# A per-slot one-column product that resets the next PSUM bank, and single copies out of the banks

## The diff under test

A slot's product is now followed by a product of zeros of one column, into column 511 of the next window's bank, with the start flag set; the bank's place comes from the same table word by more register operations. ScalarE no longer writes zeros, and copies each bank by itself; its semaphore of copies takes the place of the one that counted free banks, so that a half turn waits until one more window has been emptied than before. The window ends are listed for every window, and the DMA of each window waits for its own copy. The idle products behind the stage go over the six banks in turn, instead of one bank.

```diff
-assert NW + CRING <= FREE_MASK
+FREED = 2 * CRING - 1
+assert NW + CRING + 1 <= FREE_MASK
+SPARE = 511
...
-                        if j % 2 == 0:
-                            sp.wait_ge(staged, g * STAGES + (j // 2 + 1))
+                        sp.wait_ge(staged, g * WPG + (FREED + j + 1))
...
-                                          float(CRING << FREE_SHIFT), ALU.add), False)
-            step(dve.tensor_single_scalar(tab_end[:], end_f[0:1, 1:].rearrange("p (w k) -> p w k", k=2)[:, :, 1], 1.0, ALU.add))
+                                          float(CRING + 1 << FREE_SHIFT), ALU.add), False)
+            step(dve.tensor_single_scalar(tab_end[:], end_f[0:1, 1:], 1.0, ALU.add))
...
-            for r in range(CRING):
-                if r % 4 == 0:
-                    pe.wait_ge(sums_read, r // 4 + 1)
-                pe.matmul(ps[:, r, :], zb, zw, start=True, stop=True).then_inc(slots_free, 1 if r < CRING - 1 else CRING)
+            pe.wait_ge(sums_read, 2)
+            pe.matmul(ps[:, 0, :], zb, zw, start=True, stop=True).then_inc(staged, FREED)
...
-            def bank_of(word, place):
-
-                bits = fresh("bank")
-                if place == HU - 1:
-                    pe.reg_alu(bits, word, LAST_SHIFT, ALU.logical_shift_right)
-                    return psf[:, ds(pe.snap(bits, donate=True, min_val=0, max_val=CRING - 1) * 512, LO)]
-                top = CRING - 1 << BANK_BITS * place
-                pe.reg_alu(bits, word, (1 << BANK_BITS) - 1 << BANK_BITS * place, ALU.bitwise_and)
-                return psf[:, ds(pe.snap(bits, donate=True, min_val=0, max_val=top) * (512 >> BANK_BITS * place), LO)]
+            def banks_of(word, place):
+
+                bank, after = fresh("bank"), fresh("after")
+                if place == 0:
+                    pe.reg_alu(bank, word, 1 << BANK_BITS, ALU.python_mod)
+                else:
+                    shift = LAST_SHIFT if place == HU - 1 else BANK_BITS * place
+                    pe.reg_alu(bank, word, shift, ALU.logical_shift_right)
+                    if place < HU - 1:
+                        pe.reg_alu(bank, bank, 1 << BANK_BITS, ALU.python_mod)
+                pe.reg_alu(after, bank, 1, ALU.add)
+                pe.reg_alu(after, after, CRING, ALU.python_mod)
+                return (psf[:, ds(pe.snap(bank, donate=True, min_val=0, max_val=CRING - 1) * 512, LO)],
+                        psf[:, ds(pe.snap(after, donate=True, min_val=0, max_val=CRING - 1) * 512 + SPARE, 1)])
...
-                        pe.wait_ge(slots_free, pe.snap(free, donate=True, min_val=1, max_val=FREE_MASK))
-                    pe.matmul(bank_of(word, u % HU), ohA[h][:, u % HU, :], ohB[h][:, u % HU, :], start=False,
+                        pe.wait_ge(staged, pe.snap(free, donate=True, min_val=1, max_val=FREE_MASK))
+                    bank, next_bank = banks_of(word, u % HU)
+                    pe.matmul(bank, ohA[h][:, u % HU, :], ohB[h][:, u % HU, :], start=False,
                               stop=True, skip_group_check=True).then_inc(pairs_done, 1)
+                    pe.matmul(next_bank, zb, zw[:, 0:1], start=True, stop=True, skip_group_check=True)
...
-            for _ in range(IDLE_MM):
-                pe.matmul(ps[:, COEF_BANK, :], zb, zw, start=True, stop=True)
+            for i in range(IDLE_MM):
+                pe.matmul(ps[:, i % CRING, :], zb, zw, start=True, stop=True)
...
-                for i in range(STAGES):
-                    act.reg_alu(pair_end, last_ends[i], MASK, ALU.bitwise_and)
-                    act.wait_ge(pairs_done, act.snap(pair_end, min_val=1, max_val=S))
-                    if not first:
-                        act.wait_ge(ct_in[i], g * 32)
-                    bank = (phase * WPG + 2 * i) % CRING
-                    act.copy(stage[:, 2 * i:2 * i + 2, :], ps[:, bank:bank + 2, 0:LO]).then_inc(staged, 1)
-                    act.wait_ge(staged, g * STAGES + (i + 1))
-                    act.copy(ps[:, bank:bank + 2, 0:LO], zeros[:].unsqueeze(1).broadcast_to([P, 2, LO])).then_inc(slots_free, 2)
+                for j in range(WPG):
+                    act.reg_alu(last_end, last_ends[j], MASK, ALU.bitwise_and)
+                    act.wait_ge(pairs_done, act.snap(last_end, min_val=1, max_val=S))
+                    if j % 2 == 0 and not first:
+                        act.wait_ge(ct_in[j // 2], g * 32)
+                    act.copy(stage[:, j, :], ps[:, (phase * WPG + j) % CRING, 0:LO]).then_inc(staged, 1)
```

More of the change, by code:

```diff
@@ L186, in build @@
         tab_count = sb("tab_count", [1, TURNS, ROW], I32)
-        tab_end = sb("tab_end", [1, NW // 2], I32)
+        tab_end = sb("tab_end", [1, NW], I32)
         dlP = sb("dlP", [P, S], F32)
@@ L381, in build @@
         rows_in = sem("rows_in")
-        slots_free = sem("slots_free")
         oh_ready = sem("oh_ready")
@@ L853, in _ @@
             peeled = -(-(H_FROM + 2 * H_TURNS + 1 - first) // HALVES)
-            assert H_FROM >= HALVES + 1 and (H_FROM + 2 * H_TURNS + 1) * U <= (TAIL_H + 1) * WPG + CRING
+            assert H_FROM >= HALVES + 1 and (H_FROM + 2 * H_TURNS) * U <= (TAIL_H + 1) * WPG + CRING - 2
             for c in range(first, first + peeled * HALVES):
@@ L1369, in window_end @@
                 return (word >> BASE) & MASK if j % 2 else word & MASK
-            last_ends = [act.alloc_register(f"last_end{i}") for i in range(STAGES)]
-            pair_end = act.alloc_register("pair_end")
+            last_ends = [act.alloc_register(f"last_end{i}") for i in range(WPG)]
+            last_end = act.alloc_register("last_end")
             def copy_windows(g, phase, first=False):
-                act.load(last_ends, tab_end[0:1, slice(0, STAGES) if first else ds(g * STAGES, STAGES)])
-                for i in range(STAGES):
-                    act.reg_alu(pair_end, last_ends[i], MASK, ALU.bitwise_and)
-                    act.wait_ge(pairs_done, act.snap(pair_end, min_val=1, max_val=S))
-                    if not first:
-                        act.wait_ge(ct_in[i], g * 32)
-                    bank = (phase * WPG + 2 * i) % CRING
-                    act.copy(stage[:, 2 * i:2 * i + 2, :], ps[:, bank:bank + 2, 0:LO]).then_inc(staged, 1)
-                    act.wait_ge(staged, g * STAGES + (i + 1))
-                    act.copy(ps[:, bank:bank + 2, 0:LO], zeros[:].unsqueeze(1).broadcast_to([P, 2, LO])).then_inc(slots_free, 2)
+                act.load(last_ends, tab_end[0:1, slice(0, WPG) if first else ds(g * WPG, WPG)])
+                for j in range(WPG):
[4 more added lines that the diff above has]
+                    act.copy(stage[:, j, :], ps[:, (phase * WPG + j) % CRING, 0:LO]).then_inc(staged, 1)
             copy_windows(0, 0, first=True)
```

## The computation

```python
h = jnp.maximum(_layernorm(x), 0.0)
row, col = src, dst
h = h @ W_in + b_in
deg = segment_sum(ones, row, N)
dis = where(deg > 0, rsqrt(maximum(deg, 1)), 0)
acc = cur = h
for _ in range(3):
    cur = segment_sum(cur[col] * (dis[row] * dis[col])[:, None], row, N)
    acc = acc + cur
x = x + (acc / 4) @ W_out + b_out
h = jnp.maximum(_layernorm(x), 0.0)
# second layer: messages by edge type, summed at dst
msg = einsum('ni,rio->nro', h, W_rel)[src, etypes] * norm
x = x + relu(segment_sum(msg, dst, N) + h_bias + h @ loop_weight)
```

## Baseline

| quantity | value |
|---|---|
| median of three runs | 965.45 us (961.57 to 965.59) |
| span of the profiled execution | 966.7 us |
| TensorE (PE) busy | 782.1 us, 81% |
| VectorE (DVE) busy | 700.6 us, 72% |
| ScalarE (ACT) busy | 375.4 us, 39% |
| GpSimd (POOL) busy | 487.1 us, 50% |

### Profiler output for the unedited kernel

One profiled execution on the slowest core, in us unless ns is written; L12 is line 12 of the kernel. 1 busy time (PEld: TensorE's weight loads), 2 busy tenths in 40 slices (PEclk: granted clock), 3 DMA queues, 4 the chain that ended last, 5 costly groups with the idle time before them and its releaser, 6 DMA issues.

```text
span 966.7 us, 27297 instructions
## 1 busy us (share of the span) xinstructions
PE 782.1 (81%) x5970; PEld 583.7 (60%) x5975; DVE 700.6 (72%) x2326; ACT 375.4 (39%) x810; POOL 487.1 (50%) x609
## 2 busy tenths in 40 slices
PE   4687667788769999996189889989888888888877
PEld 3254333345449999995167667667666666655545
DVE  7899999977735544355167777776778878878885
ACT  5654678978930000023054444433433332222100
POOL 2135433320038200101677777777777777777772
PEclk9799999977869999998589999999999999999999
DMA  4133456974420000125922112211111222211113
GB/s 126 32 93 105 126 147 154 158 147 116 114 52 2 2 1 1 34 61 152 320 56 53 53 52 53 53 52 52 54 52 52 55 52 52 54 52 52 53 53 89
DMA packets 64859, 73.38 MB, mean 76 GB/s; under 512 B 12805, under 2 KB 53180, under 8 KB 64670
## 3 DMA queue, kind: packets, MB, share of 16 engines
q1 hardware_dynamic: 48366, 37.31, 15.2%
q0 software_dynamic: 16432, 35.29, 14.2%
HBM read 43.85 MB, written 8.22 MB: 54 GB/s over the span
## 4 chain that ended last, share of the span: by engine, by line
PE 38%; DVE 22%; issue 13%; DVEq 8%; DMA 8%; POOL 7%; ACT 3%; SPq 1%; POOLq 0%; ACTq 0%
PE ps L1207 16%; PE ps L1284 13%; POOL CT L665 7%; DVE ohbuf L825 5%; DVE CT L969 5%; DMA CT<-h_dram,src_col 5%; PE ps L1110 5%; DVE CT L972 3%; DVEq L972 3%; DVE u L825 3%; PE ps L1263 2%; DVEq L128 2%; DMA CT<-stage 2%; DVEq L969 2%; DVE ohbuf L820 2%
## 5 line engine op out<-in xcount | busy, mean ns | idle before, releaser
L665 POOL DMA_INDIRECT CT<-h_dram,src_col x391 | 370.2, 947 | 125.6 <-issue 104.3
L1284 PE MATMUL ps<-CT 128*128 128x256 f32 x1180 | 302.5, 405 | 64.0 <-DVE CT L969 33.0
L1284 PEld LDWEIGHTS ps<-CT 128*128 128x128 f32 x1180 | 203.1, 191 | 157.6 <-issue 140.9
L972 DVE SCALAR_TENSOR_TENSOR CT<-ps,dlP,CT 128x256 f32<-128x256 f32 x580 | 279.7, 482 | 4.4
L969 DVE COPY CT<-CT 128x128 f32 x590 | 147.8, 250 | 123.9 <-PE ps L1284 61.9
L1444 ACT COPY CT<-ps 128x256 f32<-128x256 f32 x200 | 77.7, 388 | 305.3 <-PE ps L1284 302.0
L1110 PE MATMUL ps<-ohbuf 128*128 128x400 bf16 x395 | 105.4, 377 | 36.6 <-DVE ohbuf L825 17.0
L1207 PE MATMUL ps<-u,CT 128*128 128x192 bf16 x1250 | 105.0, 247 | 1.5 <-DVEq L934 0.9
L1207 PEld LDWEIGHTS ps<-u,CT 128*128 128x128 bf16 x1250 | 103.0, 98 | 2.8 <-DVEq L898 1.2
L1382 ACT CAST stage<-ps 128x800 bf16<-128x800 f32 x100 | 82.3, 823 | 52.1 <-PE ps L1110 48.1
L1263 PE MATMUL ps<-CT 128*128 x800 | 95.8, 278 | 6.8 <-ACT CT L1444 4.6
(11 more groups left out here) (187 smaller groups left out, 663.0 us busy)
## 6 DMA issues: line engine op xcount, KB each, us to landing
CT<-stage SPq DMA_DIRECT2D x200, 100.0 KB, 3.3
u<-types_dram POOLq DMA_DIRECT2D x49, 128.0 KB, 3.5
CT<-h_dram,src_col POOLq DMA_INDIRECT x391, 2.5
coef_dram<-coef_out POOLq DMA_DIRECT2D x49, 64.0 KB, 3.7
CT<-coef_dram SPq DMA_DIRECT2D x1, 3048.0 KB, 12.8
out<-CT SPq DMA_DIRECT2D x4, 256.0 KB
ohbuf<-x SPq DMA_DIRECT2D x3, 320.0 KB, 4.4
x_dram<-ohbuf SPq DMA_DIRECT2D x3, 320.0 KB, 2.4
```

The costliest lines, as they stand in the source:

```text
L665: pool.indirect_dma_start(out=gring[:, (j + 1) % GRING, :], out_offset=None, in_=h2_dram, in_offset=bass.IndirectOffsetOnAxis(ap=src_col[: ...
L972: dve.scalar_tensor_tensor(kpair[:, u, :, :], nodes.unsqueeze(1).broadcast_to([P, BASES, WIN]), dl, coef_flat[:, ds(tiles * -BASES + NT * ...
L1284: pe.matmul(ps[:, ds(summed.place(counts[u][0], RING), 1), 0:WIN * BASES], gpair[:, u, :], kpair[:, u, :, :].rearrange("p b d -> p (b d)") ...
```

## A guess before measuring

The prediction took VectorE to bound the counting stage up to 193 us and no engine to be full from there to 271 us; 965.5 - 9 (waits removed) + 13 (product and register work) gave about 969 us, range 951 to 986.

## Measured

Slower: a run takes 10.4% more time than it did.

The kernel takes 1065.12 us with the change (median of four runs, 1064.29 to 1065.75), against 965.52 us before in the same comparison. The ratio is 1.1038 with a 95% interval of 1.1013 to 1.1062: 10% slower.

What follows compares the result with a forecast made beforehand.

Steps and rivals of the forecast that it cites:

- The relief of ScalarE: Counting stage: dropping ScalarE's zero writes (83.0 us) and pairing of copies takes TensorE's waits away, saving 9 us at most.
- The product itself: Counting stage, TensorE: each of 590 added one-column products takes some 31 ns, less than the register work.
- The size of the register work: Counting stage, TensorE: one to three more 46 ns register instructions a slot, 75 to 170 ns with the product.
- The cover by VectorE: Up to 193 us VectorE's 0.4 us a slot mostly covers additions; behind, half of 12 to 27 us might hide.
- The way to the other side: Counting stage: register instructions run ahead, additions hide, waits for ScalarE vanish: 953 us; faster by over 0.5% had 0.31.

## Review

### Why the prediction was wrong

The main cause: the register instructions that make the bank addresses hold up TensorE's own sequencer, and its pace became the limit of the whole counting stage. The change took 99.6 us more; with the same number of products, but at the slot's own address, which needs no second computation, and with the masking of before instead of modulos, the kernel took 963.93 us (it resets no bank for the next window; its other work is that of the change). A second address in registers added 49.7 us to that, the modulos 51.5 us (in that step the product also moved behind the slot's and into the next bank). On the kernel before, the modulo arithmetic alone cost 27 us. The low clock is not needed for it: from 48 to 97 us, at a granted clock of 0.99, TensorE began 123 slots with one address and 103 with the second.

**The relief of ScalarE: right.** The prediction gave at most 9 us for it, since TensorE had waited only 9.8 us for the zero writes. Single copies without zero writes and without the product brought 7.6 us. The reason was right in part: ScalarE's 83.0 us of zero writes lay off the path. But TensorE's waits for it did not go away, they were 13.6 us in that kernel, while ScalarE waited 30.3 us for the DMAs that empty its tile.

**The product itself: right.** The prediction took 31 ns for it from the degree sums, and left the register work as the larger part. Measured at the slot's own address, 590 products with their weight loads cost 5.5 us, 9 ns each.

**The size of the register work: wrong, and the first step that failed.** The prediction priced one to three fused register instructions at 46 ns each, 75 to 170 ns a slot with the product, because 46 ns was what such an instruction took before; in its sum the product and the register work came to 13 us. They measured 106.7 us (1065.12 us, against 958.47 us with single copies, no zero writes and no product), and at the full clock a slot went from 0.22 to 0.49 us. A fused instruction costs by what is fused: with a shift, two modulos and an addition it took 177 ns (139 to 183), against 32 ns for the single AND that it replaced. And its duration is not its whole price. Taking the second address away shortened a slot from 0.35 to 0.22 us, 0.13 us, though the two fused instructions show 60 and 37 ns, where the one that was left shows 46 ns: 51 ns less in all. The other 0.08 us or so stand in no row as busy time. Most of it lies around the added instruction of 37 ns: with it the weight loads of the two products start 0.11 us apart, without it 0.02 us. The Trainium skill (Perfetto Trace Analysis, Sequencer-only Instruction) says that the profiler reports only the execution of an instruction that the sequencer itself carries out, and has its fetch and decode ahead of the reported span. The traces agree in so far as the slot is lengthened by 0.08 us more than the durations account for; that these are fetch and decode, no run here shows.

**The cover by VectorE: wrong, and this made the miss large.** The prediction let VectorE's pace of 0.4 us a slot cover the addition up to 193 us, and half of the rest hide in waits. It left out what else the sequencer does in order with the slots: it loads table words in each turn or two (541 ns in the middle up to 180 us, 343 ns behind that), reads the free count and starts the twelve products of the coefficients. At 0.22 us a slot this fitted under VectorE's turn: from 48 to 97 us, with VectorE full, TensorE began 123 slots. With the second address, at 0.35 us, it began 103 in the same stretch, and with the change 87, so that the stage slowed down where the prediction had it covered. VectorE's waits for TensorE show it: 17.0 us before, 35.4 us with the modulos alone, 91.3 us with the change. The modulos alone left 114 slots in that stretch: there VectorE's pace still hid a part, which is the likely reason why they cost 27 us alone, but 51.5 us on top of the second address, where little spare time was left.

**The way to the other side (953 us), that register instructions run ahead of the products and hide: wrong.** What run ahead there is does not cover them. At the full clock, 12 us held 21 slots with the change, at half the clock 20, so the array does not set the pace; before, the same two stretches had held 32 and 33. The low clock, 0.50 through most of the stage, came with the register work: the kernel with the product at one address ran at a mean of 0.952. The Trainium skill (TensorE: Matmul & The Clock Gate, Wait — 56ns, not 53.3ns?) states that the sequencer's clock stays the same whatever the array does. Equal counts of slots at both levels agree with it.

### What to carry to other kernels

In a loop of small products with addresses from registers, count the sequencer's instructions per product as a resource of its own, loads of table words included, and compare that sum with the pace of the engine that bounds the stage. A second product at an address already computed was nearly free here (5.5 us for 590), a second address took a slot from 0.22 to 0.35 us, and a modulo in a register is far from a mask (177 ns in the middle for the fused instruction with two modulos, 32 ns for the mask): keep masks, or put the ready offset into the table, which no run here tried. Busy time of TensorE doesn't show this limit. Engines upstream that begin to wait for the products do: VectorE waited 17.0 us before, 52.6 us with the second address alone and 91.3 us with the change. TensorE's idle time that ends with "issue" is no safe sign: ahead of the slots' products it was 108.0 us before and 146.6 us with the change, but 82.4 us with the second address alone, which cost 49.7 us.

### What the runs showed of the hardware

- In the slots, a fused register instruction on TensorE's sequencer took 37 to 70 ns where it makes an offset with no shift and no modulo in it, 83 to 108 ns with the shift for the last place of a half turn, and 133 to 191 ns with one or two modulos; an AND by itself took 32 ns.
- A register instruction of 37 ns between two products kept their weight loads 0.11 us apart, which started 0.02 us apart without it. In all, the second address lengthened a slot by 0.13 us, about 0.08 us more than the shown durations.
- The granted TensorE clock was mostly 0.50 (1.2 GHz) from 120 us on with the change, while TensorE started a slot only every half microsecond; with the product at one address the mean over the whole run was 0.952, with the change 0.849. TensorE's busy time rose at the same time (892.3 against 782.1 us): the one-column products came in (118.3 us in the records), and a slot's product lasts 492 ns in the middle instead of 341 ns in the records. Higher busy time went with fewer slots in each microsecond.
